# A deep transformer stack on one core: last hidden unit as one product set, last down product behind the next scores, and the order of roundings in two early stages

**Profiler page.** One profiled execution on the slowest core, in us unless ns is written; L12 is line 12 of the kernel. 1 busy time (PEld: TensorE's weight loads), 2 busy tenths in 40 slices (PEclk: granted clock), 3 DMA queues, 4 the chain that ended last, 5 costly groups with the idle time before them and its releaser, 6 DMA issues. The chain is left out here.

```text
span 4220.8 us, 70160 instructions
## 1 busy us (share of the span) xinstructions
PE 3889.4 (92%) x27516; PEld 2084.3 (49%) x27516; DVE 2706.7 (64%) x4529; ACT 2085.8 (49%) x5411; POOL 1286.4 (30%) x1056
## 2 busy tenths in 40 slices
PE   7978879797999999999999999999999999997988
PEld 3543344343555555555555555555555555553543
DVE  2444457635777777777777877777777876774432
ACT  2322222124566566655666666665566666662232
POOL 0002000003523553345533552355533652330000
PEclk9989999898999999999999999999999999998899
DMA  2000000002100210011100210011100210010000
GB/s 64 1 23 1 13 20 1 20 1 83 36 14 19 59 34 19 19 42 41 36 19 14 59 39 14 19 49 45 27 16 19 59 34 19 14 39 13 1 24 20
DMA packets 70827, 114.54 MB, mean 27 GB/s; under 512 B 21676, under 2 KB 41321, under 8 KB 70249
## 3 DMA queue, kind: packets, MB, share of 16 engines
q1 hardware_dynamic: 70504, 110.11, 9.5%
HBM read 61.85 MB, written 4.19 MB: 16 GB/s over the span
## 5 line engine op out<-in xcount | busy, mean ns | idle before, releaser
L1933 POOL TENSOR_TENSOR l2f_by_token<-l2f_by_token,l2f_sin_part 128x512 f32<-128x512 f32 x384 | 509.4, 1329 | 1649.7 <-DVE l2f_sin_part L1755 1649.7
L41 PE MATMUL l2f_ps<-l2f_wqkv,l2f_xs 128*128 128x512 f32 x1152 | 680.3, 591 | 36.9 <-DVE l2f_sin_part L1755 31.4
L2011 ACT ACTIVATE l2f_by_token<-l2f_ps,l2f_neg_max 128x128 f32<-128x128 f32 x1536 | 548.8, 417 | 61.3 <-DVE l2f_neg_max L1763 61.3
L1939 POOL TENSOR_TENSOR l2f_by_token<-l2f_by_token,l2f_rnorm 128x512 f32<-128x512 f32 x384 | 399.2, 1071 | 176.8 <-ACT l2f_rnorm L1989 176.8
L42 PE MATMUL l2f_ps<-l2f_wqkv_low,l2f_xs 128*128 128x512 bf16 x1152 | 452.2, 393 | 0.0
L43 PE MATMUL l2f_ps<-l2f_wqkv,l2f_xs_low 128*128 128x512 bf16 x1152 | 449.8, 390 | 0.0
L1751 DVE TENSOR_TENSOR l2f_by_token<-l2f_ps,l2f_rotary 128x512 f32<-128x512 f32 x384 | 263.2, 685 | 207.7 <-ACT l2f_qk_squares L1978 203.6
L1978 ACT ACTIVATE l2f_qk_squares<-l2f_ps 128x512 f32<-128x512 f32 x384 | 224.3, 591 | 338.4 <-PE l2f_ps L43 338.4
L2011 ACT ACTIVATION_READ_ACCUMULATOR l2f_by_token<-l2f_ps,l2f_neg_max 128x1 f32 x1536 | 380.5, 256 | 0.0
L1613 PE MATMUL l2f_ps<-l2f_qT,l2f_wo 128*128 128x512 f32 x768 | 378.4, 615 | 0.0
L41 PE MATMUL l2f_ps<-l2f_xn_high,l2f_w 128*128 128x512 f32 (+1 forms) x576 | 321.1, 557 | 32.6 <-DVE l2f_lows L1837 29.5
(11 more groups left out here) (454 smaller groups left out, 7481.8 us busy)
## 6 DMA issues: line engine op xcount, KB each, us to landing
l2f_v_by_window<-l2f_v_by_window SPq DMA_DIRECT2D x168, 256.0 KB, 3.1
l2f_by_token<-in_L_ffn_Wqkv SPq DMA_DIRECT2D x72, 256.0 KB, 2.9
l2f_by_token<-in_L_ffn_W SPq DMA_DIRECT2D x36, 256.0 KB, 3.0
l2f_wo<-in_L_ffn_Wo SPq DMA_DIRECT2D x6, 1024.0 KB, 5.7
l2f_rotary<-in_rotary SPq DMA_DIRECT2D x6, 512.0 KB, 3.7
x<-in_xT SPq DMA_DIRECT2D x2, 1024.0 KB, 6.5
l0f_w<-in_L_ffn_W SPq DMA_DIRECT2D x2, 1024.0 KB, 5.6
l1f_weights<-in_L_ffn_w SPq DMA_DIRECT2D x2, 1024.0 KB, 6.4
```

The source lines that it names most:

```text
L41: pe.matmul(out, weights[0].bitcast(F32R), moving[0].bitcast(F32R), start=start, stop=False)
L1933: pool.tensor_tensor(part, part, tsn[:, n % 2, :], ALU.add).then_inc(rope_ready.sem, 1)
L1939: pool.tensor_tensor(view, view, r, ALU.mult).then_inc(tok_ready.sem, 1)
L2011: ins = act.activation(prob[:, p % 2, (a2 * NT + t) * P:(a2 * NT + t + 1) * P], ps[:, h % 4, t * P:(t + 1) * P], ACT.Exp, bias=negmax[:, h ...
```

**Starting point.**

- median of three runs: 4222.41 us (4207.19 to 4238.32)
- the profiled execution's own time: 4222.58 us
- its span: 4220.8 us
- TensorE busy: 3889.4 us, 92%
- VectorE, ScalarE, GpSimd busy: 2706.7, 2085.8, 1286.4 us
- granted TensorE clock, mean: 0.972
- TensorE busy from 1400 to 2000 us (local transformer): 574.60 us of 600
- TensorE busy from 0 to 540 us: 454.34 us of 540

**Computes.**

```python
def _L0_xattn_ref(x, cond, w_q, w_k, w_v, w_out, b_out):      # 16 heads of 64
    q, k, v = split_heads(x @ w_q), split_heads(cond @ w_k), split_heads(cond @ w_v)
    attn = softmax(einsum('bqhd,bkhd->bhqk', q, k) * 64 ** -0.5)
    return einsum('bhqk,bkhd->bqhd', attn, v) @ w_out + b_out

def _mole(x, W, b, A, Bm, Rw):
    gates = softmax(x @ Rw)
    zg = einsum('bsd,edr->ebsr', x, A) * gates
    return x @ W + b + (1 / R) * einsum('ebsr,erh->bsh', zg, Bm)
# L0_ffn: _mole(relu(_mole(x, W1, ...)), W2, ...), hidden size 1024

def _L2_ffn_ref(x, ...):                                       # the local transformer
    for i in range(6):
        x = attn_layer(shift_tokens(x), Wqkv[i], q_scale[i], k_scale[i], Wo[i]) + x
        x = ffn_layer(shift_tokens(x), ln_g[i], ln_b[i], W1[i], b1[i], W2[i], b2[i]) + x
    return x
# attn_layer: l2norm and rotary on q and k, 16 heads of 64, windows of 64 tokens that look one window back
# ffn_layer:  hg = layernorm(x) @ W1 + b1; a, gate = split(hg); (a * gelu(gate)) @ W2 + b2, 682 hidden units
```

**Patch.** Local transformer: the pieces of the hidden units become 4 of 128, one of 106 and one of 64. W1's columns are laid out anew when they are loaded, so that the value and the gate columns of the last piece stand side by side: its up is one product set of 128 columns in bank 0, and gelu reads partitions 64 to 127 of it. The weights come in 14 blocks instead of 9, and the bias in 5 transfers instead of 1. The order at the end of a pass is down 3, up 5, two turns, first scores, down 4, two turns; down 5 stands in the next attention behind the second scores, and its addition to x on VectorE behind the second head. The table load of ScalarE that followed the last gelu stands ahead of the first exponentials. First attention: the value product of head pair 0 is ahead of the next batch's query pieces, the layernorm steps of a later batch have other places, and in the lead only one value input product is ahead of scale. Mole: GpSimd's split of the second weights waits for the split of the first.

```diff
-                order.append(("value", b, j))
+            (value of j == 0 ahead of the query pieces, the others behind them, as before)
...
-                if i == len(main) // 2:
+                if i == len(main) // 2 - (2 if WIDE else 0):
                     order += norm[1:2]
+                if i == len(main) // 2 + 1 and WIDE:
+                    order += norm[2:3]
                 order.append(piece)
-            order += norm[2:3]
+            if not WIDE:
+                order += norm[2:3]
...
-        for b in range(B):
-            lead.append(("val_in", b))
-        lead += [("scale", 0)] + [("query", 0, c) for c in range(NC)] + [("mean", 1)]
+        lead += [("val_in", 0), ("scale", 0)] + [("val_in", b) for b in range(1, B)]
+        lead += [("query", 0, c) for c in range(NC)] + [("mean", 1)]
...
-    FR = F - (NF - 1) * P
+    FR = P // 2
+    ROWS = [P] * (NF - 2) + [F - FR - (NF - 2) * P, FR]
+    FIRST = [sum(ROWS[:f]) for f in range(NF)]
...
+        w1_parts = [(0, 0, BANK), (BANK, BANK, F - BANK), (F, 2 * F - FR, FR), (F + FR, F, BANK), (F + FR + BANK, F + BANK, F - FR - BANK)]
...
-                       (3, 5): [("down", 3), ("up", 5), ("down", 4)]}
+                       (3, 5): [("down", 3), ("up", 5)]}
...
-            return order + last[0:2] + ["scores"] + ([("down", 5)] if ffn else []) + last[2:4]
+            return order + last[0:2] + ["scores"] + ([("down", 4)] if ffn else []) + last[2:4]
...  TensorE, attention:
                     if i + 1 < NP:
                         scores(it, i + 1)
+                    if i == 0 and before is not None:
+                        down(before, NF - 1)
                     if i >= 1:
                         turn_prob(i - 1)
...  TensorE, up:
-                for half in (1, 0):
+                if f < NF - 1:
+                    parts = [(ROWS[f], 0, F + FR + FIRST[f]), (ROWS[f], 1, FIRST[f])]
+                else:
+                    parts = [(2 * FR, 0, F - FR)]
+                for rows, bank, first in parts:
                     for k in range(KD):
...  VectorE, attention (finish adds down's result and the bias to x):
                     if h + 2 < H:
                         maximum(it, h + 2)
+                    if h == 1 and it:
+                        finish(it - 1)
...  ScalarE, rest:
-                        act.activation(gate[0:rows, :], ps[0:rows, 0, :], ACT.Gelu, bias=b1[0:rows, 1, f:f + 1])\
+                        at = slice(0, rows) if f < NF - 1 else slice(FR, 2 * FR)
+                        act.activation(gate[0:rows, :], ps[at, 0, :], ACT.Gelu, bias=b1[at, 1, f:f + 1])\
                             .then_inc(gate_ready.sem, 1)
-                        gelu_last = f < NF - 1
-                        if not gelu_last:
-                            act.preload_act_table_set("natural_log_exp_and_others")
+                        gelu_last = True
...  GpSimd, mole:
             pool.wait_ge(w2_loaded.sem, 16)
+            pool.wait_ge(w1_split.sem, 1)
```

More of the change, by code:

```diff
@@ L245, in heads @@
                         order += [("exact", b, j + 1), ("shift", b, j + 1)]
+                    if j == 0:
+                        order.append(("value", b, j))
                     share = len(pieces) * (j + 1) // NP - len(pieces) * j // NP
@@ L248, in heads @@
                     order += pieces[start:start + share]
-                    order.append(("value", b, j))
+                    if j:
+                        order.append(("value", b, j))
                 return order
@@ L1364, in local_transformer @@
         cleared = s.sig("cleared")
-        wo_loaded, ffn_loaded = s.sig("wo_loaded", 16), s.sig("ffn_vectors_loaded", 16 * 3)
+        wo_loaded, ffn_loaded = s.sig("wo_loaded", 16), s.sig("ffn_vectors_loaded", 16 * 7)
         tab_loaded, tab_ready = s.sig("tables_loaded", 16 * 3), s.sig("tables_ready")
@@ L1371, in local_transformer @@
                       for n in UNITS for k in range(KD)]
[L1372 to L1375, removed]
+        w1_parts = [(0, 0, BANK), (BANK, BANK, F - BANK), (F, 2 * F - FR, FR), (F + FR, F, BANK), (F + FR + BANK, F + BANK, F - FR - BANK)]
+        w1_source = {to: source for to, source, _ in w1_parts}
+        ffn_blocks = [("L2_ffn_W1", w1, w1_low, P, slice(k, k + 1), slice(to, to + width))
+                      for k in range(KD) for to, _, width in w1_parts]
+        ffn_blocks += [("L2_ffn_W2", w2, w2_low, P, slice(f, f + 2), slice(0, D)) for f in range(0, NF - 2, 2)]
+        ffn_blocks += [("L2_ffn_W2", w2, w2_low, ROWS[f], slice(f, f + 1), slice(0, D)) for f in (NF - 2, NF - 1)]
         qkv_split = s.sig("wqkv_split", 2 * len(qkv_blocks))
@@ L1447, in load_block @@
                     sp.wait_ge(split.sem, split.at(l, 2 * (n - SLOTS) + 2))
-                source = a[name][bass.ds(l, 1), chunks.start * P:(chunks.stop - 1) * P + rows, columns]
+                first = FIRST[NF - 1] if chunks.start == NF - 1 else chunks.start * P
+                if name == "L2_ffn_W1":
+                    columns = slice(w1_source[columns.start], w1_source[columns.start] + columns.stop - columns.start)
+                source = a[name][bass.ds(l, 1), first:first + (chunks.stop - 1 - chunks.start) * P + rows, columns]
                 width = (chunks.stop - chunks.start) * (columns.stop - columns.start)
@@ L1483, in _ @@
                     .then_inc(ffn_loaded.sem, 16)
-                sp.dma_start(b1[:, :, :], a["b1_columns"][one, :, :].rearrange("l p (g k) -> p (l g) k", g=2))\
-                    .then_inc(ffn_loaded.sem, 16)
+                b1_in = a["b1_columns"][one, :, :].rearrange("l p (g k) -> p (l g) k", g=2)
+                sp.dma_start(b1[:, :, 0:NF - 1], b1_in[:, :, 0:NF - 1]).then_inc(ffn_loaded.sem, 16)
+                spill = P - ROWS[NF - 2]
+                for half in range(2):
+                    to = half * FR
+                    sp.dma_start(b1[to:to + spill, half, NF - 1:NF], b1_in[P - spill:P, half, NF - 2:NF - 1], allow_slow_non_contiguous=True)\
+                        .then_inc(ffn_loaded.sem, 16)
+                    sp.dma_start(b1[to + spill:to + FR, half, NF - 1:NF], b1_in[0:FR - spill, half, NF - 1:NF], allow_slow_non_contiguous=True)\
+                        .then_inc(ffn_loaded.sem, 16)
                 sp.dma_start(b2[:, :], a["b2_columns"][one, :, :].rearrange("l p k -> p (l k)"))\
@@ L1575, in scores, with attention @@
                 ins.then_inc(s_ready.sem, 1)
-            def attention(it):
+            def attention(it, before):
                 def turn_prob(p):
@@ L1639, in up @@
             def up(it, f):
-                rows = P if f < NF - 1 else FR
                 if f == 0:
@@ L1646, in up @@
                     pe.wait_ge(hidden.sem, hidden.at(it, f))
-                for half in (1, 0):
+                if f < NF - 1:
[3 more added lines that the diff above has]
+                for rows, bank, first in parts:
                     for k in range(KD):
-                        columns = slice(half * F + f * P, half * F + f * P + rows)
-                        ins = split_matmul(pe, ps[0:rows, 1 - half, :], (w1[:, k, columns], w1_low[:, k, columns]),
+                        columns = slice(first, first + rows)
+                        ins = split_matmul(pe, ps[0:rows, bank, :], (w1[:, k, columns], w1_low[:, k, columns]),
                                            (xn[:, k, :], xn_low[:, k, :]), start=k == 0, stop=k == KD - 1)
@@ L1654, in down @@
             def down(it, f):
-                rows = P if f < NF - 1 else FR
+                rows = ROWS[f]
                 pe.wait_ge(g_ready.sem, g_ready.at(it, f + 1))
@@ L1697, in _ @@
             for it in range(PASSES - 1):
-                attention(it)
+                attention(it, it - 1 if it else None)
                 rest(it, it + 1)
-            attention(PASSES - 1)
+            attention(PASSES - 1, PASSES - 2)
             rest(PASSES - 1, None)
@@ L1777, in take_out, with finish @@
                 dve.tensor_copy(qT[:, p, :], ps[:, 6, :]).then_inc(o_taken.sem, 1)
+            def finish(it):
+                dve.wait_ge(z_ready.sem, z_ready.at(it, 1))
+                for m in range(KD):
+                    xm = x_of(m, it, 1)
+                    ins = dve.scalar_tensor_tensor(out=xm, in0=ps[:, 4 + m, :], scalar=b2[:, m:m + 1], in1=xm,
+                                                   op0=ALU.add, op1=ALU.add)
+                ins.then_inc(x_done.sem, 1)
             def attention(it, nxt, qkv_of=None):
@@ L1843, in rest @@
                         f = at[0]
-                        rows = P if f < NF - 1 else FR
+                        rows = ROWS[f]
                         dve.wait_ge(up_ready.sem, up_ready.at(it, f + 1))
                         dve.wait_ge(gate_ready.sem, gate_ready.at(it, f + 1))
-                        dve.scalar_tensor_tensor(out=gate[0:rows, :], in0=ps[0:rows, 1, :], scalar=b1[0:rows, 0, f:f + 1],
```

(2 more changed lines are left out.)

**Forecast.** TensorE, 96% busy in the local transformer, was taken to set the pace, with time to be had at the seam between passes. 22 + 6.5 + 3 = 31.5 us less turned 4222 into 4191 us, range 4163 to 4212.

**Effect.** The kernel now needs 0.77% less time.

| | before | after |
|---|---|---|
| median | 4217.27 us (19 runs, 4206.41 to 4238.32) | 4179.01 us (19 runs, 4173.27 to 4208.49) |
| ratio | | 0.9923, 95% interval 0.991 to 0.9936 |
| span of the profiled execution | 4220.8 us | 4183.7 us |

The change makes the kernel faster by 0.77%: about 32 us by the ratio, 38 us by the two medians. The forecast was 4191 us, 31.5 us less than before, within a range of 4163 to 4212 us; the measured 4179 us lies in that range. Sixteen of the 19 executions took 4173 to 4194 us at a mean granted clock of 0.968 to 0.975, and three took 4206 to 4208 us at 0.963 to 0.965.

The account below looks back on a forecast made before the run.

Parts of the forecast that it names:

- TensorE's spared work bounds the gain, 55 us at most: Seam between local transformer passes: one 128-column product set instead of two of 42 spares about 2.3 us per pass.
- Most of it isn't collected; 0.9 us per pass, 22 us in all: Local transformer seam: after all waits, 0.9 us per pass remains as gain, 22 us in 24 passes.
- ScalarE's gelu behind its table load sets the first scores: Seam: gelu can't start before its table load ends at 1995.94, so first scores come only 1 to 1.9 us earlier.
- The late update of x gives 1 us back: Next attention: VectorE's 1.41 us update moves behind four normalisations and maxima; first turned probabilities wait, costing about 1 us.
- The rest of the spared work simply becomes waiting: Seam: of about 2.3 us of TensorE work spared per pass, only 0.9 us was counted as gain.
- What moving the downs is worth: Attention's start: the last down product fills the stretch where TensorE waits 1.49 us for exponentials.
- The mole, 6.5 us: Mole's start: VectorE's weight split without GpSimd beside it takes 2.8 instead of 6.58 us; with rounding, some 6.5 us gained.
- The first attention, 3 us: First attention: the new order gains an estimated 3 us from TensorE's waits for roundings.

**Why the prediction was right, and where it was not.**

The main cause of the outcome is the seam between two passes of the local transformer. One product set of 64+64 columns instead of two of 42 takes 1.38 us of TensorE instead of 3.79. An ordinary pass fell from 116.9 to 115.8 us, and the transformer from its first to its last projection from 2750.0 to 2722.6 us, 27.4 of the 37.1 us between the two profiled executions.

- **TensorE's spared work bounds the gain, 55 us at most.** Right as a bound. In the passes of the local transformer its busy time fell by 43 us, compared with a kernel whose transformer is unchanged and whose trace lacks the same records.
- **Most of it isn't collected; 0.9 us per pass, 22 us in all.** Right in size: 1.1 us per ordinary pass. The passes that come behind a load of new projection weights became 1.3 to 2.1 us shorter in this pair of traces, but with the transformer's part alone they took 118.0 us, 0.2 to 1.1 us less than before, so the rest isn't shown to be the change's.
- **ScalarE's gelu behind its table load sets the first scores.** This is the step that failed. With the last gelu replaced by the identity, two table loads fewer in each seam, an ordinary pass still took 115.8 us. What came last was GpSimd's normalisation of the second tile of turned queries and keys: with its first two tiles cut to 64 of 512 columns a pass took 115.4 us. TensorE waits for GpSimd for 32.4 us in the local transformer, where it waited for none before. The size came out well by luck, since the gelu's chain ends only 0.4 us ahead of GpSimd's. GpSimd's chain could be read from the trace of before:

```profile
1994.79 4.05 POOL L1939 TENSOR_TENSOR l2f_by_token<-l2f_by_token,l2f_rnorm 128x512 f32<-128x512 f32 x4 [1.03 <-ACT l2f_rnorm L1989]
```

These are four tiles of about 1 us each, so the second ends near 1996.8. TensorE, held by the long up and the down behind it until 1998.36, never waited for it. With an up of 1.38 us from 1993.09 on and the down moved away, it is ready for the turns at about 1994.5, before GpSimd has even begun the first tile.
- **The late update of x gives 1 us back.** Right: the first turn of probabilities waits for it 17.8 us in 23 passes, 0.8 us each.
- **The rest of the spared work simply becomes waiting.** Incomplete: the new gaps can also bring TensorE's clock down. With only the new last unit put in, the kernel took 4212 us, ratio 0.9987, although ordinary passes were at 115.8 us; in 5 of 23 seams the granted clock fell to its lower level of 1.2 GHz after waits of 0.25 and 1.15 us, and each such pass took about 120 us. With four useless products in that gap and nothing else changed, no seam fell in the trace and the kernel's ratio was 0.9948. In the kernel before, TensorE waited 0.40 us in that place, since the long up had let the other engines catch up, and none of its seams fell. The Trainium skill, page "TensorE: Matmul & The Clock Gate", section "HAM oscillation — how this bites in real kernels", describes a clock that falls again and again when TensorE waits 3 to 5 us for a transfer between groups of products, and advises to arrange the work so that it stays busy. These runs show the same kind of fall behind waits of little more than 1 us, and there the measurement decides.
- **What moving the downs is worth.** It was taken to fill the attention's start. In ordinary passes the new places of the downs, of the update of x and of the table load together are worth nothing: 115.8 us with the old places as with the new ones. They turned gaps of 0.25 and 1.15 us into 1.06, 0.35 and 0.28 us. The falls were 1 in the trace of the full change and 6 in that of the transformer's part alone, the same code in other surroundings, so their number isn't a property of the code alone. What decides in which seam the clock falls stays open.
- **The mole, 6.5 us.** Not shown as a gain of the change, though the collision it rests on is real. VectorE's two splits took 4.40 and 6.58 us beside GpSimd's and 1.23 and 2.29 us without it (2.8 us had been put for the second). In the profiled pair the mole lost 13.9 us. But the collision came only where TensorE entered the stage at half clock: without GpSimd's wait two traces had it (186.2 and 186.3 us) and three had not (172.3 us), and the four traces with the wait all entered at full clock. With the wait alone the kernel took 5 us less by the ratio, with an interval that holds 1 (0.9987, 0.9972 to 1.0002). An estimate agrees: 13.9 us in two of five executions would be 5.6 us on average, if the wait saved all of it.
- **The first attention, 3 us.** Not shown. The order alone gave 0.9996 with an interval of 0.9976 to 1.0015.
- **Not foreseen.** The last attention took 8.5 us more, at a granted clock of 0.79 instead of 0.83. Kernels without the new order took 163.7 to 176.4 us there and kernels with it 163.7 to 173.6; it isn't the change's.

So the sum came near for reasons that are in part luck: the seam gave more than its 22 us in the traces (27.4), the mole's and the first attention's terms aren't shown, and the last attention moved the other way by its clock.

The ratios of the parts, 0.9967 for the transformer's, 0.9987 for the mole's and 0.9996 for the attentions', multiply to 0.9950; the whole is 0.9923. The difference of 0.0027 is within an estimated half-width of 0.0036 from the four intervals, so it may be noise. The clock goes the same way: all ten executions with the transformer's part alone ran at a mean granted clock of 0.963 to 0.968, while 16 of the 19 of the full change ran at 0.968 to 0.975; its other three, at 0.963 to 0.965, took 4206 to 4208 us. In the two traces the clock falls at the seams cost 12.4 us against 1.6. Why the full change has fewer of them wasn't found.

**What to carry to other kernels.**

Work taken from the busiest engine is worth only what the next chains behind it allow: list every chain that ends at the seam, with its end in us (here gelu, normalisation, copy), before naming one. Then look at what stands in the hole. A seam in which TensorE now waits a little can lose more by its clock (4.2 us in a seam that fell) than the removed work gave (1.1 us a pass), so where nothing useful fits there, compare with a version that fills it with idle products. And a collision of two engines that depends on who comes first should be judged by several traces.

**What the runs showed of the hardware.**

- The granted clock fell from 2.4 to 1.2 GHz behind waits of only 1.15 us with 0.25 us ahead of them, in 5 of 23 seams of the same shape in one trace, and stayed there for about 10 us.
- A set of three products with a 42-column stationary side took 0.95 us (3.79 us for four), with 128 columns 0.69 us (1.38 us for two) and with 106 columns 0.67 us. The products with 42 columns were slower than the full ones, not just as slow; the cause stays open.
- VectorE's 1.23 us operation took 4.40 us beside GpSimd's, ending 1.08 us after GpSimd's first operation did, while one that had begun before GpSimd's kept its 2.28 us.
